# A convolution tower written out round by round: five products in place of six for two neighbouring outputs, and layer three in the next round

**Trace summary.** One profiled execution on the slowest core, in us unless ns is written; L12 is line 12 of the kernel. 1 busy time (PEld: TensorE's weight loads), 2 busy tenths in 40 slices (PEclk: granted clock), 3 DMA queues, 4 the chain that ended last, 5 costly groups with the idle time before them and its releaser, 6 DMA issues. The chain is left out here.

```text
span 936.5 us, 12160 instructions
## 1 busy us (share of the span) xinstructions
PE 782.9 (84%) x4371; PEld 585.4 (63%) x4371; DVE 601.4 (64%) x1445; ACT 307.4 (33%) x506; POOL 216.9 (23%) x253
## 2 busy tenths in 40 slices
PE   0059999899979999799989767878788888799987
PEld 0016655466645655466656456877788887689977
DVE  4917746685557846414555556799889989654377
ACT  0033424433542325434232220502232331146433
POOL 3100000000000000000000002646678879148301
PEclk9999998899988999799999759999999999999999
DMA  1350340005100060000000016000000000200000
GB/s 57 44 128 1 45 99 1 1 4 108 33 1 1 13 119 0 0 1 1 1 1 1 0 49 264 1 1 1 1 1 1 1 1 1 73 4 1 1 1 26
DMA packets 22564, 25.45 MB, mean 27 GB/s; under 512 B 17052, under 2 KB 21212, under 8 KB 21404
## 3 DMA queue, kind: packets, MB, share of 16 engines
q1 hardware_dynamic: 22508, 24.74, 11.2%
HBM read 21.05 MB, written 3.66 MB: 26 GB/s over the span
## 5 line engine op out<-in xcount | busy, mean ns | idle before, releaser
L564 PE MATMUL ps<-h,w 128*128 128x400 f32 x720 | 293.9, 553 | 1.4 <-ACT h L632 1.3
L564 PEld LDWEIGHTS ps<-h,w 128*128 128x128 f32 x720 | 141.4, 203 | 107.1 <-issue 104.5
L724 DVE COPY h<-ps 128x800 f32<-128x800 f32 (+2 forms) x58 | 56.6, 976 | 100.3 <-PE ps L564 99.6
L577 PEld LDWEIGHTS ps<-averager,sq 128*100 128x100 f32 (+2 forms) x1024 | 100.0, 172 | 23.3 <-ACT sq L625 19.0
L625 ACT ACTIVATE sq<-h 128x800 f32<-128x800 f32 (+2 forms) x58 | 49.8, 859 | 180.8 <-DVE h L724 180.8
L577 PE MATMUL ps<-averager,sq 128*100 128x1 f32 (+2 forms) x1024 | 100.5, 228 | 8.8 <-ACT sq L625 8.4
L632 ACT ACTIVATE h<-h,lnp 128x800 f32<-128x800 f32 (+2 forms) x58 | 60.5, 1043 | 83.4 <-DVE h L755 81.5
L1075 PE MATMUL pt<-for_pe,ident 128*128 128x156 f32 (+2 forms) x420 | 68.2, 322 | 23.5 <-DVE for_pe L1274 23.5
L755 DVE TENSOR_TENSOR h<-h,ps 128x400 f32<-128x400 f32 (+2 forms) x116 | 60.0, 559 | 38.8 <-PE ps L593 38.8
L604 ACT ACTIVATE h<-ps,lnp 128x800 f32<-128x800 f32 x64 | 63.4, 1011 | 64.7 <-PE ps L525 64.5
L1112 POOL MEMSET eye<- 128x169 f32 x1 | 0.2, 242 | 362.6 <-PE pt L860 362.6
(11 more groups left out here) (272 smaller groups left out, 1154.6 us busy)
## 6 DMA issues: line engine op xcount, KB each, us to landing
late<-windows_dram SPq DMA_DIRECT2D x24, 375.0 KB, 7.6
gate_w<-in_gate_w SPq DMA_DIRECT2D x1, 3456.0 KB, 12.8
up_w<-in_up_w SPq DMA_DIRECT2D x1, 3456.0 KB, 19.1
windows_dram<-parts SPq DMA_DIRECT2D x12, 250.0 KB, 6.2
acts<-in_down_w SPq DMA_DIRECT2D x1, 1728.0 KB, 9.7
w<-in_w SPq DMA_DIRECT2D x1, 1024.0 KB, 6.1
xs<-in_x SPq DMA_DIRECT2D x4, 252.5 KB, 4.6
out_tokens<-hidden SPq DMA_DIRECT2D x6, 96.0 KB, 1.6
```

What stands on the lines that cost most here:

```text
L564: mm = pe.matmul(out, w[:, L.first_tap + t, :], source(l, s, 2 * p + c, t), start=(t == 0), stop=(t == L.taps - 1))
L577: mm = pe.matmul(var_ps[0:L.w, at:at + 1], sq[:, n["var"] % 2, c, q * L.w:(q + 1) * L.w], averager[:, 0:1], start=True, stop=True)
L724: nc.vector.tensor_copy(joined(l, s, p, r).rearrange("p (c b) t -> p c b t", c=2), ypair[n["bank"]][:, :, 0:L.cols].rearrange("p c (b t) - ...
```

**Old kernel.**

- time, median of three runs: 936.58 us
- profiled execution's own time: 938.41 us
- its span: 936.5 us
- mean granted clock of TensorE: 0.939
- TensorE busy: 782.9 us (84%), 4371 matmul records
- VectorE busy: 601.4 us (64%)
- ScalarE busy: 307.4 us (33%)
- GpSimd busy: 216.9 us (23%)

**Reference program.**

```python
CONVS = [(128, 10, 5)] + [(128, 3, 2)] * 4 + [(128, 2, 2)] * 2      # channels, taps, stride
h = x[:, None, :]                                                    # x: 64 x 4000
for w, g, b, s in zip(conv_ws, ln_gs, ln_bs, strides):
    h = _conv1d(h, w, s)
    h = jnp.swapaxes(h, -2, -1)
    h = _fp32_layernorm(h, g, b)                                     # over the 128 channels
    h = jnp.swapaxes(h, -2, -1)
    h = jax.nn.gelu(h, approximate=False)
...
h = _fp32_layernorm(swapaxes(h, 1, 2)) @ proj_w + proj_b
h = h + attention(layernorm(h))
h = h + experts(layernorm(h))
```

**Change tried.** Layers one to three keep their inputs in two planes, even and odd positions (layer zero's products write the planes by taking every other window). Two neighbouring outputs share an input position, so each is written as the product of the first (or negated third) tap with a difference of even positions, the middle tap with odd positions, and one common product, of the sum of the outer taps with the even position between them. GpSimd makes the differences, ScalarE copies the common product out of PSUM, and VectorE adds it where it copied before. The common product has a PSUM bank of its own; variances and rows share another, with waits that keep them apart. The layer's amount of work beside that is the same. All rounds are written out with no loop, in a new order: a step marked "+" is done for the next round, one marked "-" for the round before, and the end of layer three falls among the next round's layer-one steps. There are four sets of row buffers in place of two.

```diff
+SETS = 4
+PAIRED = (1, 2, 3)
+RING = 2
...
+ROUND_ORDER = """
+    conv.1.0.0 half.1.0.1 prep.0.0.4 first.0.0.5 -var.3.1.0 -norm.3.1.0 conv.1.0.1 var.1.0.0 -scale.3.0.0 prep.0.0.5 half.1.0.2
+    first.0.1.0 prep.0.0.6 conv.1.0.2 prep.0.0.7 prep.0.0.8 var.1.0.1 -rows.3.1.0 half.1.0.3 prep.0.0.9 first.0.1.3 conv.1.0.3
+    var.1.0.2 prep.0.0.10 first.0.1.6 first.0.1.2 -scale.3.0.1 -gelu.3.0.0 var.1.0.3 half.1.1.0 norm.1.0.0 conv.1.1.0 half.1.1.1
+    rows.1.0.0 -scale.3.1.1 -scale.3.1.0 -gelu.3.1.0 conv.1.1.1 scale.1.0.2 var.1.1.0 prep.0.0.11 first.0.1.5 first.0.1.4
+    scale.1.0.1 scale.1.0.0 gelu.1.0.0 var.1.1.1 first.0.1.7 half.1.1.2 prep.0.0.12 scale.1.0.3 gelu.1.0.1 conv.1.1.2 prep.0.0.13
+    half.1.1.3 conv.1.1.3 half.2.0.0 scale.1.0.7 scale.1.0.4 var.1.1.2 scale.1.0.6 gelu.1.0.3 scale.1.0.5 gelu.1.0.2 var.1.1.3
...
+    +prep.0.0.2 var.3.0.0 +first.0.0.2 half.3.1.0 norm.3.0.0 conv.3.1.0 +half.1.0.0 +prep.0.0.3 rows.3.0.0
+"""
...
+def tower_plan():
 
     order = []
-
-    def conv(l, s, p, *between):
-
-        order.append(("half", l, s, p))
-        for step in between:
-            step()
-        order.append(("conv", l, s, p))
-
-    def step(what, l, s, p=0):
-        return lambda: order.append((what, l, s, p))
-
-    var = lambda l, s, p: step("var", l, s, p)
-    norm = lambda l, s: step("norm", l, s)
-    rows = lambda l, s: step("rows", l, s)
-
-    def scale(l, s, *chunks):
-        def add():
-            for c in chunks:
-                order.append(("scale", l, s, c))
-                if c % 2:
-                    order.append(("gelu", l, s, c // 2))
-        return add
-
-    def first(batch):
-
-        return step("first", 0, batch // GROUP, batch % GROUP)
-
-    def ahead(*batches):
-
-        def add():
-            for b in batches:
-                if not last:
-                    order.append(("first", 1, b // GROUP, b % GROUP))
-        return add
-
-    def prep(a, b):
-        for k in range(a, b):
-            if not last:
-                order.append(("prep", 0, 0, k))
-
-    prep(0, 2)
-    conv(1, 0, 0, first(9))
-    prep(2, 4)
-    conv(1, 0, 1, first(10), var(1, 0, 0))
-    prep(4, 7)
-    conv(1, 0, 2, first(11), var(1, 0, 1))
-    prep(7, 11)
-    conv(1, 0, 3, first(12), var(1, 0, 2))
-    prep(11, 12)
-    conv(1, 1, 0, first(13), var(1, 0, 3), norm(1, 0))
-    prep(12, 13)
-    conv(1, 1, 1, first(14), rows(1, 0), var(1, 1, 0), scale(1, 0, 0, 1))
-    scale(1, 0, 2, 3)()
-    prep(13, 14)
-    conv(1, 1, 2, first(15), var(1, 1, 1), scale(1, 0, 4, 5))
-    scale(1, 0, 6, 7)()
-    conv(1, 1, 3, var(1, 1, 2))
-    conv(2, 0, 0, var(1, 1, 3), norm(1, 1))
-    conv(2, 0, 1, rows(1, 1), var(2, 0, 0), scale(1, 1, 0, 1))
-    scale(1, 1, 2, 3)()
-    conv(2, 1, 0, ahead(0), scale(1, 1, 4, 5), var(2, 0, 1), norm(2, 0))
-    scale(1, 1, 6, 7)()
-    conv(2, 1, 1, ahead(1), rows(2, 0), var(2, 1, 0), scale(2, 0, 0, 1))
-    scale(2, 0, 2, 3)()
-    conv(3, 0, 0, ahead(2), var(2, 1, 1), norm(2, 1))
-    ahead(3)()
-    rows(2, 1)()
-    ahead(4)()
-    scale(2, 1, 0, 1)()
-    var(3, 0, 0)()
-    scale(2, 1, 2, 3)()
-    norm(3, 0)()
-    conv(3, 1, 0, rows(3, 0), scale(3, 0, 0, 1))
-    if not last:
-        ahead(5, 6)()
-        var(3, 1, 0)()
-        norm(3, 1)()
-        ahead(7, 8)()
-        rows(3, 1)()
-        scale(3, 1, 0, 1)()
-        return counted(order)
...
+        shared_ps = ps[:, 6, :]
+        var_ps = ps[:, 7, 256:512]
+        rows_ps = ps[:, 7, 0:256].bitcast(BF16)
+
+        h0 = sb("h0", [P, 2, GROUP, 2, ROW0 // 2])
+        h1 = sb("h1", [P, 2, GROUP, 2, L1.row // 2])
+        h2 = sb("h2", [P, 2, GROUP, 2, L2.row // 2])
+        h3 = sb("h3", [P, ROUNDS, 2, GROUP, 2, L3.row // 2])
+        diff = sb("diff", [P, RING, 800])
+        shared = sb("shared", [P, RING, 400])
...
+        def plane(l, slot, p, parity, cut):
+
+            n = 2 * LAYERS[l].per_chunk
+            return (h0, h1, h2)[l - 1][:, slot, n * p:n * p + n, parity, cut]
+
+        def diffs(l, at, cut):
+
+            return diff[:, at, :].rearrange("p (b t) -> p b t", t=LAYERS[l].pos)[:, :, cut]
...
+                for what, r, l, s, p, n in plan:
+                    if what == "phases":
+                        spread_phases(r)
+                    elif what == "half" and l in PAIRED:
+                        at, pos = n["paired"] % RING, LAYERS[l].pos
+                        pool.wait_ge(*inputs_of(r, l, s, p))
+                        if n["paired"] >= RING:
+                            pool.wait_ge(y_ready, pair_of(plan, n["paired"] - RING) + 1)
+                        here, behind = (plane(l, s, p, 0, slice(a, a + pos)) for a in range(2))
+                        to, n = diffs(l, at, slice(0, pos)), LAYERS[l].per_chunk
+                        for half in range(2):
+                            rows = slice(half * n, half * n + n)
+                            pool.tensor_tensor(to[:, rows, :], here[:, rows, :], behind[:, rows, :], ALU.subtract).then_inc(diff_ready, 1)
...
-                                       win[:, b * POS0 + h * 400:b * POS0 + h * 400 + 400], start=True, stop=True)
+                                       win[:, b * POS0 + h:(b + 1) * POS0:2], start=True, stop=True)
...
+                    elif what == "half" and l in PAIRED:
+                        if n["conv"] == 0:
+                            pe.wait_ge(weights_ready, 2)
+                        pe.wait_ge(*inputs_of(r, l, s, p))
+                        out = in_banks(l, ypair[n["bank"]][:, :, 0:L.cols])
+                        for c in range(2):
+                            pe.matmul(out[:, c, :, :], w[:, L.first_tap + 1, :], plane(l, s, p, 1, slice(c, L.pos, 2)), start=True, stop=False)
+                        if n["paired"]:
+                            pe.wait_ge(shared_taken, n["paired"])
+                        pe.matmul(shared_ps[:, 0:L.cols].rearrange("p (b t) -> p b t", t=L.pos // 2), w_sum[:, l - 1, :],
+                                  plane(l, s, p, 0, slice(1, L.pos, 2)), start=True, stop=True).then_inc(shared_ready, 1)
+                    elif what == "conv" and l in PAIRED:
+                        pe.wait_ge(diff_ready, 2 * (n["paired"] + 1))
+                        out = in_banks(l, ypair[n["bank"]][:, :, 0:L.cols])
+                        for c in range(2):
+                            mm = pe.matmul(out[:, c, :, :], w[:, L.first_tap + 2 * c, :], diffs(l, n["paired"] % RING, slice(c, L.pos, 2)),
+                                           start=False, stop=True)
+                        mm.then_inc(y_ready, 1)
...
+                    elif what == "var":
+
+                        pe.wait_ge(y_taken, number_of(plan, "conv", r, l, s, p, "pair") + 1)
+                        if n["norm"]:
+                            pe.wait_ge(var_read, n["norm"])
+                        if n["rows"]:
+                            pe.wait_ge(rows_ready, n["rows"])
...
+                    elif what == "half" and l in PAIRED:
+                        act.wait_ge(shared_ready, n["paired"] + 1)
+                        act.copy(shared[:, n["paired"] % RING, :], shared_ps[:, 0:L.cols]).then_inc(shared_taken, 1)
...
+                ends = [w[:, t:t + 3 * len(PAIRED):3, :] for t in (0, 2)]
+                steps.done(nc.vector.tensor_tensor(w_sum[:, :, :], *ends, ALU.add))
+                steps.settle()
+                steps.done(nc.vector.tensor_scalar(ends[1], ends[1], -1.0, None, ALU.mult))
...
+                        dve.wait_ge(y_ready, n["pair"] + 1)
+                        to, src = joined(l, s, p, r), in_banks(l, ypair[n["bank"]][:, :, 0:L.cols])
+                        if l in PAIRED:
+                            dve.wait_ge(shared_taken, n["paired"] + 1)
+                            both = shared[:, n["paired"] % RING, :].rearrange("p (b t) -> p b t", t=L.pos // 2)
+                            nc.vector.tensor_tensor(to, src, both.unsqueeze(1).broadcast_to([P, 2, 2 * L.per_chunk, L.pos // 2]),
+                                                    ALU.add).then_inc(y_copied, 1)
+                        else:
```

More of the change, by code:

```diff
@@ new lines @@
+ROUND_ORDER = """
[5 more added lines that the diff above has]
+    half.1.1.3 conv.1.1.3 half.2.0.0 scale.1.0.7 scale.1.0.4 var.1.1.2 scale.1.0.6 gelu.1.0.3 scale.1.0.5 gelu.1.0.2 var.1.1.3
+    norm.1.1.0 conv.2.0.0 half.2.0.1 rows.1.1.0 conv.2.0.1 scale.1.1.0 scale.1.1.1 gelu.1.1.0 var.2.0.0 scale.1.1.3 scale.1.1.2
+    gelu.1.1.1 scale.1.1.5 scale.1.1.6 +first.0.0.3 +first.0.0.7 scale.1.1.4 gelu.1.1.2 scale.1.1.7 gelu.1.1.3 var.2.0.1 half.2.1.0
+    +phases.0.0.0 norm.2.0.0 +first.0.0.0 conv.2.1.0 rows.2.0.0 half.2.1.1 +prep.0.0.0 scale.2.0.0 +first.0.1.1 scale.2.0.1
+    gelu.2.0.0 conv.2.1.1 scale.2.0.3 scale.2.0.2 gelu.2.0.1 +first.0.0.6 +prep.0.0.1 var.2.1.0 var.2.1.1 half.3.0.0 norm.2.1.0
+    +first.0.0.4 conv.3.0.0 +first.0.0.1 rows.2.1.0 scale.2.1.3 scale.2.1.2 gelu.2.1.1 scale.2.1.1 scale.2.1.0 gelu.2.1.0
```

(212 more changed lines are left out.)

196 lines of the change are left out of this document (21 added, 175 removed).

**Forecast.** TensorE was taken to set the time from about 80 to 540 us. The terms: 937 - 46 (products) - 10 (gaps) - 8 (clock) + 8 (waits) = 881 us; predicted 880 us, range 860 to 907 us.

**Effect.** Change in run time: -3.0%.

The changed kernel takes 908.13 us (median of four runs, 903.9 to 909.3); the kernel before takes 936.21 us over its four runs. The ratio is 0.9696, with a 95% interval from 0.9658 to 0.9735: faster by about 28 us, half of the 56 us that were forecast, and 1 us outside the stated range of 860 to 907 us.

What follows compares the result with a forecast made beforehand.

Steps and rivals of the forecast that it cites:

- TensorE bounds the tower: From about 80 to 540 us TensorE sets the time; between 100 and 500 us it is busy for 373 us.
- Fifty-six products, 46 us: Layers one to three: six products of a pair become five, 56 go, 42 us at full clock, 46 at mean price.
- The new order closes 10 us of gaps: TensorE's idle time, 27 us between 100 and 500 us: layer three among next-round work closes 10 us of gaps.
- A better clock, 8 us: Stretches holding the later layers, at a clock of 0.86: the new order gains some 8 us from a better clock.
- New waits, 8 us: Waits for the difference, the shared bank, and the joint bank of variances and rows add 8 us.
- the three waits that the term named: Waits for the difference, the shared bank, and the joint bank of variances and rows, 8 us together.
- The price of a difference on GpSimd: GpSimd's subtraction of 800 columns a pair: 0.9 us for each half of 400, 1.8 us a pair, 100 us in all.
- The rival, 1 us of wait for every difference, 945 us: GpSimd starts late behind each GELU, 56 pairs each wait 1 us or more, clock drops: 945 us; no chance of its own.

**Why the prediction was right and wrong.**

The main cause of the gain is the work taken off TensorE, which bounds the tower: 112 of its f32 records (56 of 336 products in layers one to three) are gone. With six products in the new order the kernel ran at 0.999 of the time before (0.9957 to 1.0022), with five at 0.9696 (0.9658 to 0.9735). In this order the products alone make the difference, 39.0 us of work at full clock by the traces (414.6 to 375.6); going over to the new order and layout with all six products makes none.

Why only 28 us of the forecast 56 came is told by the terms. The idle time, work and clock's loss below are TensorE's in the tower of the profiled runs: time with no matmul record running, time of the records at full clock, and what the lower clock added.

- **TensorE bounds the tower.** Right. It is busy for 371 of the 400 us from 100 to 500 us, 373 before, and all of the change lies in the tower.
- **Fifty-six products, 46 us.** Too large by 4 to 7 us. The 46 came from a mean price of 0.82 us that held half-clock time, and the clock was then counted once more in a term of its own. The full-clock price, 0.75 us, gives 42. The work fell by 42.4 us (418.1 to 375.6), but only 39.0 us of that, 0.70 us a product, is the step from six products to five; the other 3.5 us came with order and layout, and no run shows by what.
- **The new order closes 10 us of gaps.** Right in size. With six products in it, idle time in the tower was 32.9 us against 42.5. The run had the new layout and waits as well, so it does not show the order alone.
- **A better clock, 8 us.** This is the step that failed, in direction. The clock's loss rose by 9.7 us, from 37.0 to 46.7, so the term was off by about 18 of the 22 us by which the profiled tower missed the sum. I took fewer gaps for a better clock. But the loss was 46.7 us too with six products in the new order, where gaps were fewest. The order puts variance steps (the sums of squares) together, each 16 records of one column, and the clock falls in the middle of busy time. A fall in the changed kernel at 284.3 us, by windows (busy TensorE, weight loads, VectorE, ScalarE, GpSimd; then the granted clock), then by its timeline:

```profile
277.30:284.30 7.00, 7.00 (x49) 5.04 (x48) 5.39 (x10) 4.64 (x6) 0.25 (x1) 1.00 0.01 2
284.30:287.70 3.40, 3.40 (x6) 1.67 (x5) 3.02 (x13) 1.33 (x2) 1.41 (x2) 0.50 0.00 0
```

```profile
280.05 1.49 PE L536 MATMUL ps<-averager,sq 128*100 128x1 f32 x16
281.40 0.87 PE L476 MATMUL ps<-late,w_stack 90*128 90x400 bf16 x4
282.11 0.33 PE L553 MATMUL ps<-rows,pick 96*128 96x400 bf16 x1
282.28 1.50 PE L536 MATMUL ps<-averager,sq 128*100 128x1 f32 x16
283.64 2.43 PE L499 MATMUL ps<-h,w 128*128 128x400 f32 x4
```

  TensorE was busy for all of the 7.00 us before it fell from 2.4 to 1.2 GHz, and 32 of its 49 records there had one column. With these records at the same places but 80 columns wide, no such fall was left and half-clock time went from 105.0 to 55.2 us. That ties those falls to the form of these records. It does not show the one column alone as the cause, since that run also had the averaging matrix as weights in place of the squares. The eight falls cost 13.7 us in the changed kernel, against none of their kind in the kernel before, while the falls behind gaps went from 37.0 to 33.0 us. The wide records took away some of those too, as the clock's loss fell to 22.9 us, and they took 26.5 us more of work, so that the time stayed (0.9725). The Trainium skill, "TensorE: Matmul & The Clock Gate", section "What's actually happening", says that "the default state is throttled, and activity releases the throttle"; the trace agrees, as long as busy in the profile is not taken for activity (the clock fell after 7.00 us of 7.00 busy).
- **New waits, 8 us.** The size came out by luck: from six to five products in the new order, idle time rose by 8.3 us, but none of the three waits that the term named is in it. TensorE had 0.0 us of idle time ahead of the products on differences and 0.0 us ahead of the shared product, and no variance step waited for the rows. The price of a difference on GpSimd was right (0.9 us a half, 895 ns measured). What TensorE waited for longer was VectorE: 13.8 us against 10.8 for the deviations, and 2.9 us against none at layer zero's products for VectorE's sum of a pair. VectorE's small products of the deviations took 394 ns in the mean in place of 166. Without the differences they took 166 ns again, TensorE's wait for the deviations was 10.8 us again, and the kernel ran at 0.9614 (0.9559 to 0.967), 7.7 us better than the changed one by the ratios, with intervals that overlap a little.
- **The rival, 1 us of wait for every difference, 945 us.** It did not come. Its danger was real at another place: with six products and the old order, but the changed kernel's planes and waits, the time was 1020.26 us, since the first half of a pair needs the GELU of both chunks (45.1 us of waits against 1.3 before). The new order buys that back, about 82 us by the ratios with six products, of which 55 are idle time and 25 the clock's loss. It needs the packed variances for it: one swap that put a half of layer three ahead of a variance step, with one like it in layer one, cost 19 us. How much of the 82 us is the bank that variances and rows share was not tried by itself.

The choice of run holds 6 us of the miss: the towers of the profiled runs differ by 34 us, the medians by 28.

**What to carry to other kernels.**

When a change pairs neighbouring outputs, price the removed work at full clock and the clock by itself, and look for the step that now needs more inputs before it can begin: it is there that the order decides (0.9696 with a new order, 1.0831 with the old). An engine that is busy by the profile can still lose its clock; count the records of one column that stand together, and read the granted clock in a window around them. Before moving such cheap records apart, see what wait they fill.

**What the runs showed of the hardware.**

- TensorE's clock fell with 0.0 us of idle time in the 7 us ahead of it, eight times in the changed kernel's tower; in the kernel before every fall had at least 0.4 us of idle ahead. With 80-column records in the same places (and the averaging matrix as their weights) all eight were gone. The 7 us are a length chosen for looking back.
- A one-column f32 record and an 80-column one do not take the same time: 16 one-column records fill 1.49 us at full clock, and the 80-column form added 26 ns a record, so that a denser record buys clock at its own price.
- VectorE's operations with all inputs in SBUF can stretch under GpSimd's differences. Of the 24 products of 8 columns in the changed kernel's tower, 13 ran beside no difference and took 166 ns in the mean, 11 ran beside one and took 664 ns. The multiplications by the spread rows, which have one input in PSUM, did not stretch: 566 ns without a difference beside them, 570 ns with one. In the changed kernel, while GpSimd's four differences run from 157.48 to 160.90 us:

```profile
157.48 3.42 POOL L457 TENSOR_TENSOR diff<-h 128x400 f32<-128x400 f32 x4 [9.28 <-PE ps L476]
...
160.15 0.77 DVE L114 TENSOR_TENSOR ts<-vs,rs 100x8 f32<-100x8 f32 x1
...
160.95 0.17 DVE L116 SCALAR_TENSOR_TENSOR us<-ts,rs 100x8 f32<-100x8 f32 x1
```

  The product of 8 columns ends with GpSimd's work, after 0.77 us; the next step takes 0.17. The Trainium skill, "SBUF — State Buffer", section "SBUF: two separate sides", says that VectorE and GpSimd share a port pair under an exclusive lock that whichever starts first holds for its whole instruction, and that a VectorE operation with two SBUF inputs is among those that contend. The trace agrees: the stretched product has two SBUF inputs and ends 0.02 us after the last difference.
